# Mixture of experts behind a wide attention: six weight sets split during the attention, slot table by one-hot matmuls, router inside the mixture

## The edit

Six sets (experts 0 to 4 and the shared one) are split by GpSimd during the wide attention, along with the router's weights, the constants and the spare DRAM rows; experts 5 to 7 are split in pieces in mixture steps 10 to 24. The router's matmuls and bias move into the mixture's block. The table is made on chip: for each token tile and each of its four choices a one-hot matrix of lanes (128 by 128, by VectorE) is multiplied by one-hot slot tiles times row number and weight (117 columns, by GpSimd), 32 matmuls that add up in one PSUM bank in mixture steps 2 to 4. To make room, the attention's `pt_hi` and `pt_lo` lie in the buffers of the turned tokens, and the lanes and the late pieces use `z`.

```diff
-SHARED_SLOT = 6
-LATE = ((8, 7), (7, 6))
+SHARED_SLOT = 5
+LATE = (5, 6, 7)
+FIRST_LATE_STEP = TT + 2
-FROM_LATE = 8
+KINDS = 3
+LOW_FACTOR = 2048.0
...
-def wide_attention(m, ident, operands, values, result, n_keys, heads, dh, preload, aside):
+def wide_attention(m, ident, operands, values, result, n_keys, heads, dh, probs_t, preload, aside):
...
-    late = [(n, slot, a, b) for n, slot in LATE for a, b in PIECES]
-    late_step = {i if i < len(PIECES) else i - len(PIECES) + TT + 2: i for i in range(len(late))}
+    late = [(e, a, b) for e in LATE for a, b in PIECES]
+    late_step = {FIRST_LATE_STEP + i: i for i in range(len(late))}
+    table_step = {2: range(0, 3), 3: range(3, 6), 4: range(6, TT)}
+    last_table_step = max(table_step)
+    late_tile = {TT * (e - TOP): (i + 1) * len(PIECES) for i, e in enumerate(LATE)}
...
         def rank_experts(dve):
             step = m.vchain.step
+            dve.wait_ge(m.products.sem, m.products.at(1))
+            step(dve, dve.tensor_tensor(gate, logits.rearrange("p (t e) -> p t e", e=EXPERTS),
+                                        rb.unsqueeze(1).to_broadcast([P, TT, EXPERTS]), ALU.add))
...
-            step(dve, dve.tensor_scalar(slot_tile, slot_tile, float(1 - P * SLOT_TILES), None, ALU.mult))
-            dve.scalar_tensor_tensor(table_rows, slot, float(SLOT_TILES), slot_tile, ALU.mult,
-                                     ALU.add).then_inc(m.placed.sem, 1)
+            shape = [P, TT * TOP, SLOT_TILES]
+            step(dve, dve.tensor_tensor(tile_hit.rearrange("p t k n -> p (t k) n"),
+                                        routing.tiles[:, :].unsqueeze(1).to_broadcast(shape),
+                                        slot_tile.rearrange("p t k -> p (t k)").unsqueeze(2)
+                                        .to_broadcast(shape), ALU.is_equal))
+            step(dve, dve.scalar_tensor_tensor(lane, slot_tile, -float(P), slot, ALU.mult, ALU.add))
+
+            step(dve, dve.tensor_tensor(kinds[:, :, :, 0], routing.tokens[:, :, :], lane, ALU.subtract))
+            step(dve, dve.tensor_copy(kinds[:, :, :, 1], weight))
+            step(dve, dve.tensor_tensor(weight, weight, kinds[:, :, :, 1], ALU.subtract))
+            dve.tensor_scalar(kinds[:, :, :, 2], weight, LOW_FACTOR, None, ALU.mult)\
+               .then_inc(m.placed.sem, 1)
+
+        def hit_lanes(dve, t):
+
+            if t == 0:
+                dve.wait_ge(m.stored.sem, m.stored.at(16 * TT))
+            dve.tensor_tensor(lane_hit[:, t, :, :],
+                              routing.lanes[:, :].unsqueeze(1).to_broadcast([P, TOP, P]),
+                              lane[:, t, :].unsqueeze(2).to_broadcast([P, TOP, P]),
+                              ALU.is_equal).then_inc(m.lanes_hit.sem, 1)
+
+        def spread_tokens(pool, t):
+            shape = [P, TOP, KINDS, SLOT_TILES]
+            pool.tensor_tensor(spread_kinds[:, t, :, :, :],
+                               tile_hit[:, t, :, :].unsqueeze(2).to_broadcast(shape),
+                               kinds[:, t, :, :].unsqueeze(3).to_broadcast(shape),
+                               ALU.mult).then_inc(m.kinds_spread.sem, 1)
+
+        def read_table(dve):
+
+            dve.wait_ge(m.tabled.sem, m.tabled.at(1))
+            n = SLOT_TILES
+            dve.tensor_scalar(rows_of, table[:, 0:n], routing.spare[:, 0:1], None, ALU.add)
+            m.vchain.step(dve, dve.tensor_copy(weights_of, table[:, n:2 * n]))
+            m.vchain.step(dve, dve.scalar_tensor_tensor(weights_of, table[:, 2 * n:3 * n], 1.0 / LOW_FACTOR,
+                                                        weights_of, ALU.mult, ALU.add))
+            dve.sem_inc(m.table_back.sem, 1)
...
             def _(sp):
-                for i in range(len(PIECES)):
-                    load_piece(i)
                 for t in range(TT):
                     sp.wait_ge(m.scaled.sem, m.scaled.at(t + 1))
                     sp.dma_start(sums_dram[t * P:(t + 1) * P, :], res[:, t, :]).then_inc(m.initial.sem, 16)
-                for i in range(len(PIECES), len(late)):
+
+                sp.wait_ge(m.tabled.sem, m.tabled.at(1))
+                for i in range(len(late)):
                     load_piece(i)
...
                 pool.wait_ge(m.placed.sem, m.placed.at(1))
-                pool.wait_ge(m.emptied.sem, m.emptied.at(48))
                 for t in range(TT):
-                    for k in range(TOP):
-                        pool.indirect_dma_start(
-                            table_dram, bass.IndirectOffsetOnAxis(ap=table_rows[:, t, k:k + 1], axis=0),
-                            routing.entries[:, t, k, :], None).then_inc(m.tabled.sem, 16)
-
-                pool.wait_ge(m.tabled.sem, m.tabled.at(16 * TT * TOP))
-                pool.dma_start(table[:, :, :], table_dram.rearrange("(p j) w -> p j w", j=SLOT_TILES))\
-                    .then_inc(m.table_back.sem, 16)
-
-                pool.wait_ge(m.table_back.sem, m.table_back.at(16))
+                    spread_tokens(pool, t)
+
+                pool.wait_ge(m.emptied.sem, m.emptied.at(32))
                 pool.wait_ge(m.stored.sem, m.stored.at(16 * TT))
+                pool.wait_ge(m.table_back.sem, m.table_back.at(1))
...
+                def fill_table(t):
+
+                    pe.wait_ge(m.lanes_hit.sem, m.lanes_hit.at(t + 1))
+                    pe.wait_ge(m.kinds_spread.sem, m.kinds_spread.at(t + 1))
+                    for k in range(TOP):
+                        ins = pe.matmul(table, lane_hit[:, t, k, :],
+                                        spread_kinds[:, t, k, :, :].rearrange("p v n -> p (v n)"),
+                                        start=t == 0 and k == 0, stop=t == TT - 1 and k == TOP - 1,
+                                        skip_group_check=True)
+                    if t == TT - 1:
+                        ins.then_inc(m.tabled.sem, 1)
...
+                route()
                 for s in range(steps + 1):
                     if s >= 1:
                         turn_hidden(s - 1)
...
                     if s == 0:
                         count_tokens()
-                    else:
+                    for t in table_step.get(s, ()):
+                        fill_table(t)
+                    if s >= 1:
                         multiply_down(s - 1)
...
                 rank_experts(dve)
                 multiply(0)
                 place_tokens(dve)
-                piece_low(late_step[0])
                 for s in range(1, steps + 2):
                     if s >= 2:
                         scale(s - 2)
+                    if s == last_table_step + 1:
+                        read_table(dve)
                     if s <= steps:
                         hidden_low(s - 1)
                     if TT <= s + 1 < steps:
                         x_low(slot_tile_of(s + 1))
                     if s < steps:
                         multiply(s)
+                    for t in table_step.get(s + 1, ()):
+                        hit_lanes(dve, t)
                     if s in late_step:
                         piece_low(late_step[s])
...
+        def prepare_mixture(pool):
...
+            for dst in (rows_dram, sums_dram):
+                pool.dma_start(dst[T:T + P, :], res[:, 0, :]).then_inc(m.emptied.sem, 16)
+            m.pchain.step(pool, pool.tensor_copy(wr[0], wr_f32[:, :, :]))
+            m.pchain.step(pool, pool.tensor_tensor(wr[1], wr_f32[:, :, :], wr[0], ALU.subtract))
+            routing.prepare(m, pool)
+            split_experts(m, pool, halves, [(e + 1, e) for e in range(SHARED_SLOT)] + [(0, SHARED_SLOT)],
+                          experts, a["moe"])
+            pool.wait_ge(m.emptied.sem, m.emptied.at(32))
...
-            def prepare_and_split(pool):
-                routing.prepare(m, pool)
-                split_experts(m, pool, staging, [(0, SHARED_SLOT), (6, 5)], experts, a["moe"])
-
-            norm_and_turn(product=Product(wo, a_t, [P] * 4, D, gated(1)), on_sync=store_rows,
-                          aside=prepare_and_split)
+            norm_and_turn(product=Product(later["L1_xattn_Wo"], a_t, [P] * 4, D, gated(1)),
+                          on_sync=store_rows)
```

More of the change, by code:

```diff
@@ L132, in __init__ @@
         self.table_back = signal("table_back")
+        self.lanes_hit = signal("lanes_hit")
+        self.kinds_spread = signal("kinds_spread")
         self.initial = signal("initial")
@@ L556, in project_narrow_values @@
     m.evacuated.close(n_tiles)
[L559 to L573, removed]
 def narrow_attention(m, ident, fold, q_scr, k_scr, values, result, n_keys, mask_rows=None, mask_bias=None,
@@ L1324, in wide_attention @@
     flat = values[:, :, :, :, :].rearrange("p b h t w -> p (b h t w)")
+    pt_hi, pt_lo = (v.rearrange("p c (n q) -> p (c n) q", q=P).rearrange("p (s j) q -> p s j q", s=2)
+                    for v in probs_t)
     with ExitStack() as mem:
@@ L1756, in __init__ @@
         self.starts = sb("starts", [1, SLOT_TILES], F32)
```

(96 more changed lines are left out.)

24 lines of the change are left out of this document (5 added, 19 removed).

## What the kernel has to compute

```python
x = x + tanh(g_xattn[1]) * L1_xattn(layernorm(x), context)      # 8 heads of 64, then @ Wo + bo

# L1_ffn, on u = layernorm(x); E = 8, K = 4, hidden 682
gate = einsum('bsd,ed->bse', u, Wg) + routing_bias
_, top_idx = top_k(gate, K)
mask = one_hot(top_idx, E).sum(-2)
weights = softmax(where(mask > 0, gate, -inf)) * mask
out = swiglu(u, Ws1, Ws2, Ws3)                                   # shared expert
h1 = einsum('bsd,ehd->ebsh', u, W1)
h2 = einsum('bsd,ehd->ebsh', u, W2)
eo = einsum('ebsh,edh->ebsd', sigmoid(h1) * h1 * h2, W3)
out = out + einsum('ebsd,bse->bsd', eo, weights)
x = x + tanh(g_ffn[1]) * out
```

## Where the time went without the edit

| | |
|---|---|
| time, median of 3 runs | 1377.77 us (1376.92 to 1378.3) |
| the profiled execution's own time | 1384.56 us |
| its span | 1382.8 us |
| mean granted TensorE clock | 0.892 of full speed |
| TensorE busy | 1093.1 us (79%) |
| VectorE busy | 912.8 us (66%) |
| ScalarE busy | 587.4 us (42%) |
| GpSimd busy | 455.2 us (33%) |
| chain that ended last, costliest line outside TensorE | 32 scatters into `table_dram`, 2% of the span |

### One profiled run, no edit

One profiled execution on the slowest core, in us unless ns is written; L12 is line 12 of the kernel. 1 busy time (PEld: TensorE's weight loads), 2 busy tenths in 40 slices (PEclk: granted clock), 3 DMA queues, 4 the chain that ended last, 5 costly groups with the idle time before them and its releaser, 6 DMA issues. The chain is left out here.

```text
span 1382.8 us, 24151 instructions
## 1 busy us (share of the span) xinstructions
PE 1093.1 (79%) x8298; PEld 618.6 (45%) x8298; DVE 912.8 (66%) x1727; ACT 587.4 (42%) x909; POOL 455.2 (33%) x393
## 2 busy tenths in 40 slices
PE   1569999996689987932557989999826699999996
PEld 0232333333223343621334337777624466666664
DVE  5668888837477747776996459999845344444442
ACT  3205787772146663221111348888613233323231
POOL 0059999000150001001300017880184723434432
PEclk9967999996779996955887999999977899999998
DMA  6332111100431100000000425552042133222222
GB/s 214 125 115 79 51 49 41 40 16 1 137 88 45 42 18 1 1 0 31 31 0 1 152 66 163 161 153 59 3 152 74 29 85 57 43 43 39 47 39 54
DMA packets 57679, 88.00 MB, mean 64 GB/s; under 512 B 11360, under 2 KB 39136, under 8 KB 57184
## 3 DMA queue, kind: packets, MB, share of 16 engines
q1 hardware_dynamic: 42992, 53.52, 12.4%
q0 software_dynamic: 14592, 33.19, 10.0%
HBM read 58.58 MB, written 22.78 MB: 59 GB/s over the span
## 5 line engine op out<-in xcount | busy, mean ns | idle before, releaser
L1135 DVE TENSOR_REDUCE part_max<-psum 128x1 f32<-128x512 f32 x256 | 165.3, 687 | 16.5 <-PE psum L1004 14.0
L1109 ACT ACTIVATE probs<-psum,mask_bias 128x1024 f32<-128x1024 f32 x128 | 142.0, 1115 | 45.3 <-PE psum L1013 43.4
L1004 PE MATMUL psum<-k_buf,q_buf 49*128 49x512 f16 x256 | 102.9, 419 | 22.0 <-DMA k_buf<-mask_scr 10.6
L2005 POOL DMA_INDIRECT sums_dram<-weighted_rows,slot_table x39 | 61.7, 1582 | 158.0 <-DVE weighted_rows L2194 145.5
L770 DVE TENSOR_REDUCE neg_max<-psum 128x1 f32<-128x512 f32 x128 | 84.1, 688 | 26.9 <-PE psum L652 23.8
L1013 PE MATMUL psum<-q_buf,k_buf 50*128 50x512 f16 x256 | 97.2, 393 | 1.3 <-ACT probs L1109 1.2
L277 PE MATMUL psum<-ident,z 128*128 128x128 f32 x96 | 27.8, 394 | 80.4 <-DVE z L1545 36.2
L2179 DVE TENSOR_TENSOR prod<-psum,silu 128x682 f32<-128x682 f32 x47 | 40.8, 869 | 70.8 <-ACT silu L2135 65.4
L172 PE MATMUL psum<-experts,slot_x_hi 128*128 x234 | 83.1, 355 | 2.6 <-issue 2.5
L2117 ACT ACTIVATE hidden_hi<-psum 128x640 f16<-128x640 f32 x47 | 33.1, 705 | 120.6 <-PE psum L2038 120.6
L1036 PE MATMUL psum<-probs,v_buf 128*32 128x256 f32 x1024 | 82.5, 395 | 1.0 <-ACT probs L1109 0.6
(11 more groups left out here) (415 smaller groups left out, 3011.1 us busy)
## 6 DMA issues: line engine op xcount, KB each, us to landing
z<-in_moe POOLq DMA_DIRECT2D x15, 512.0 KB, 4.2
k_scr<-k_t_hi SPq DMA_DIRECT2D x16, 256.0 KB
v_buf<-values SPq DMA_DIRECT2D x16, 256.0 KB, 2.4
k_buf<-k_scr SPq DMA_DIRECT2D x32, 128.0 KB, 3.0
k_scr<-k_t_lo SPq DMA_DIRECT2D x12, 256.0 KB
k_buf<-k_scr SPq DMA_DIRECT2D x32, 96.0 KB
expert_staging<-in_moe POOLq DMA_DIRECT2D x6, 512.0 KB, 4.0
z<-in_moe SPq DMA_DIRECT2D x6, 512.0 KB, 4.5
```

Of the source, the lines that this page charges most:

```text
L1004: pe.matmul(candidate_bank(h), q_buf[rows, r % bufs, t * P:(t + 1) * P], k_buf[rows, r % bufs, c * BANK:(c + 1) * BANK], start=True, stop= ...
L1109: act.activation(probs[:, u % 4, :, :], score_banks(u), ACT.Exp, bias=bias, scale=scale).then_inc(m.probs.sem, 1)
L1135: dve.tensor_reduce(part_max[:, r % 2, h, t, c:c + 1], candidate_bank(h), AX.X, ALU.max).then_inc(m.maxed.sem, 1)
```

## Expected

TensorE was taken to set the pace wherever it has work, with two holes; 24 + 0.7 + 1 + 13.2 + 2 - 2 - 0.5 - 2.4 = 36 us gained, so 1342 us, range 1335 to 1351.

## On the chip

The edit saved 2.6% of the run time.

| | before | changed |
|---|---|---|
| time, median | 1378.03 us (1376.92 to 1387.2, 4 runs) | 1344.03 us (1341.65 to 1344.64, 4 runs) |
| ratio to before | | 0.9736, 95% interval 0.9692 to 0.9779 |
| the profiled execution, its span | 1384.56 us, 1382.8 us | 1341.65 us, 1339.9 us |
| mean granted TensorE clock | 0.892 | 0.907 |

The change makes the kernel faster by 2.6%, about 36 us by the ratio and 34.0 us by the medians.

The account below looks back on a forecast made before the run.

Parts of the forecast that it names:

- The first hole: TensorE idle 25.31 us between the output projection's last transpose and the first router matmul; closing it was to gain 24 us.
- The second hole: TensorE's 13.20 us wait for the first gathered rows after 32 scatters and table read-back; closing it was to gain 13.2 us.
- One router block and one block boundary less: Between projection and mixture, one router block and one block boundary go; claimed gain 0.7 us.
- VectorE without GpSimd's splits beside it: In the projection, VectorE no longer works beside GpSimd's splits; claimed gain 1 us, a guess.
- The table's cost in the shared steps: Loss from 32 table matmuls on TensorE, 2 us, and wider VectorE work before the first hidden rows, 0.5 us.
- The ten further late pieces in the slot tiles: Ten more piece steps in the slot tiles cost 1.5 to 3 us, entered in the sum as 2.4 us.
- the slow start of the first slot tile: Lower-clock start of the first slot tile after the wait for gathered rows goes; claimed gain 2 us, an estimate.
- The strongest argument for a slower kernel: Late pieces' 512 KB loads collide with gathers and row additions: 45 us lost, about 1387 us; chance of slower 0.02.

## Review

### Why the prediction was right, and which terms were off

The forecast was 1342 us, 36 us less, in a range of 1335 to 1351 us; measured were 1344.03 us, a ratio of 0.9736, which is 36 us by the ratio and 34 us by the medians. The main cause is that two holes in TensorE's work closed, by 24.3 and 13.4 us. Each has been shown by putting its cause back alone.

- The first hole, TensorE's idle time between projection and router while GpSimd split two expert sets inside the projection's block, was put at 24 us. The stretch went from 26.0 to 1.7 us, 24.3 us less. With two sets put back into that block the kernel took 1361.22 us, 1.6% under the kernel before instead of 2.6%, and the wait was 20.2 us again. How the cost is made up is shown as well. With one set put back, the way from the projection's first matmul to the router's took 3.3 us more, 3.1 us of it inside the projection, where the splits slowed VectorE; the second set added 19.2 us, which is GpSimd's work after all others have ended.
- The second hole, the wait for the first gathered rows behind 32 scatters, was put at 13.2 us. The stretch went from 14.0 to 0.6 us. With the scatters put back alone the kernel took 1354.4 us and TensorE waited 11.97 us, though the scatters began 27 us earlier.
- One router block and one block boundary less were put at 0.7 us, from no row. The stretch from the router's first matmul to the first transposes of hidden rows became 0.4 us shorter. In the kernel with both holes put back another 0.8 us had gone between GpSimd's end and the router (1.20 to 0.43 us); in the changed kernel that lies inside the 24.3 us. So the term was somewhat small.
- VectorE without GpSimd's splits beside it was a guess of 1 us, and 1.5 us were measured in the projection (19.4 to 17.9 us); that it came near was luck, since no row stood behind it. The reason is now seen: in the kernel before, a VectorE normalisation that otherwise takes 0.41 us took 1.69 us beside a GpSimd subtraction and ended 0.15 us after it. With one set put back one took 2.17 us and the projection lost 3.1 us, so the loss depends on which instructions meet.
- The table's cost in the shared steps was the term sized too small: 2.5 us were forecast, 3.7 us net were lost (41.4 to 45.1 us). The matmuls themselves are near the forecast's 2 us: the steps with 12 and 8 of them are 6.62 and 6.40 us apart where a step without is 5.97 us, so about 1.7 us in all. For VectorE the forecast had 0.5 us, and 1.1 us were lost: its longer list ahead of step 0's hidden rows made TensorE wait 4.72 us, where it waited 3.66 us before and 2.5 us with the scatters put back alone. What is left, about 0.9 us, is time at the lower clock, for which the forecast had nothing: the six transposes behind step 1 took 1.49 us in both executions of the changed kernel and 1.07 us before, where they take 0.82 us at the higher clock. The longer wait alone doesn't keep the clock down: with two sets put back TensorE waited 4.71 us at the same place, and the transposes took 0.82 us; behind a wait of 2.52 us they took 1.41 us with the scatters put back and 0.82 us with both holes put back. What decides it stays open. Against the kernel with the scatters the on-chip table costs 4.8 us; 1.1 us of that were hidden, since the change also took a late piece out of the same list.
- The ten further late pieces in the slot tiles, put at 2.4 us, were the term that missed the other way. In the trace of the kernel before, five piece steps stood beside 0.77 us of TensorE's idle time, and the step from that to a cost of the pieces was wrong: with all fifteen left out the slot tiles took 242.9 us, with them 242.8 and, in another execution, 244.3 us. The waits for gathered rows are there without the pieces too (3.7 us). So the slot tiles became 2.6 us shorter where 0.4 us longer was forecast. Of that 2.1 us is the slow start of the first slot tile, forecast as 2 us: from its transposes to the next tile's passed 8.3 us before and 6.2 us after. The lower clock makes it: with the scatters put back, matmuls of 512 columns behind the hole follow each other every 0.43 us at a granted clock of 0.50, and in the changed kernel every 0.22 us at 1.00. What makes the last 0.5 us is open, and less than the difference between two executions.
- The strongest argument for a slower kernel was that the late pieces collide with gathers and row additions, at 3 us for each of 15 steps. It did not occur, by the same 242.9 and 242.8 us.

The terms together gave 38.5 us in the two traces where 36 us were forecast. That the totals lie so close is in part luck: the table was put 1.2 us too cheap and the late pieces 2.4 us too dear, and the profiled execution of the kernel before was 6.5 us over its median. The traces differ by 4.4 us more, 2.3 us before the projection begins and 2.1 us after the last slot tile's transposes. At the second place the clock differs: behind a wait of 2.19 us near the end, the same in all, the granted clock was 1.00 in one execution of the changed kernel and 0.84 in the other and in the kernel before, and from the last slot tile's transposes to the end the changed kernel took 27.4 and 29.0 us. No experiment was made on the first; the projection's first matmul lay between 995.4 and 998.8 us in all executions, whatever was put back.

With both holes put back together the kernel took 1375.2 us, where the changed kernel took 1344.7 us and the kernel before 1382.62 us on the same chip: the two holes are 30.5 us of 37.9 us. Of the remaining 7.4 us the traces show 3.5 us between projection and router, by the small preparations moved under the attention and a block less, and 3.2 us in the router and the shared steps, part of it the clock; none of this was put back alone.

### What to carry to other kernels

Work set aside in a block costs mainly what it reaches past the block's own last engine: of two equal pieces of work the first, which ended about with the block, cost 3.3 us, and the second 19.2 us. So look for the stage in which that engine is idle to the end, and move the last piece first. The work that stays inside isn't free: the 3.3 us came almost all from VectorE, which GpSimd's work slowed. A chain that must end before a later stage (here 32 scatters, 1.27 us each) keeps its hole when everything ahead of both is made shorter; here it took a shorter chain to close it. When small work is added to an engine that is mostly idle, look at the one moment at which the limiting engine waits for it: of the 4.8 us that the on-chip table costs, its matmuls are 1.7 us, a longer wait for VectorE's small instructions is 2.2 us, and the rest is time at the lower clock.

### What the runs showed of the hardware that was not expected

- VectorE's SBUF-to-SBUF normalisation of 128x256 float32 took 2.17 us beside a GpSimd subtraction with two inputs of 1.95 us, and 0.41 us where nothing held it; the conversion from PSUM (0.41 to 0.42 us) kept its time. A GpSimd conversion with one input did the same: beside one of 1.04 us, with one set put back, a normalisation took 1.25 us. In both cases it ended 0.14 us after GpSimd's instruction. The comparisons that make the lanes (128x512, two SBUF inputs) took 3.45 us for three while GpSimd multiplied, and 1.89 us for three when it was idle. The Trainium skill, page GPSIMD Engine Reference, section Key points, says that GpSimd shares its SBUF interfaces with VectorE, with contention for VectorE instructions in a two-port mode or with two SBUF inputs. The comparisons agree with it by these numbers, and the normalisations are consistent with it, though no run here shows which mode they ran in.
- Under the attention the same splits cost TensorE nothing: it was busy for 19.84 of 20 us with and without them.
- 32 matmuls of 128 lanes by 117 columns, which make the whole table, occupy TensorE for 2.2 us by their records (0.81, 0.81 and 0.59 us) and make the steps 1.7 us longer, where 32 indirect scatters of 128 entries of 8 bytes hold GpSimd for 1.27 us each, 41 us.
